# Second expert stage with results weighted per slot and added into the output by its scatters

**Profile.** One profiled execution on the slowest core, in us unless ns is written; L12 is line 12 of the kernel. 1 busy time (PEld: TensorE's weight loads), 2 busy tenths in 40 slices (PEclk: granted clock), 3 DMA queues, 4 the chain that ended last, 5 costly groups with the idle time before them and its releaser, 6 DMA issues.

```text
span 378.7 us, 8327 instructions
## 1 busy us (share of the span) xinstructions
PE 296.0 (78%) x2998; PEld 241.0 (64%) x2998; DVE 187.4 (49%) x580; ACT 112.3 (30%) x247; POOL 161.5 (43%) x184
## 2 busy tenths in 40 slices
PE   0191988896836899999898999998606899999930
PEld 0130454576833899999746878885402799999930
DVE  2127343657454243344132777755286455565615
ACT  1000000000161766767502332241102354454500
POOL 5777781101106455432233365544204376666330
PEclk9999999998556899999999999998555999999995
DMA  7500005992105856650030000000003776777217
GB/s 187 129 5 5 5 4 205 412 365 70 62 2 141 306 172 190 212 173 31 22 96 0 2 11 12 12 23 10 23 0 101 230 206 195 207 196 191 85 40 243
DMA packets 23045, 43.37 MB, mean 115 GB/s; under 512 B 5876, under 2 KB 13992, under 8 KB 23016
## 3 DMA queue, kind: packets, MB, share of 16 engines
q1 hardware_dynamic: 15208, 32.64, 27.6%
q0 software_dynamic: 5024, 8.07, 8.1%
q10 hardware_dynamic: 2784, 2.28, 2.0%
HBM read 36.87 MB, written 6.10 MB: 113 GB/s over the span
## 4 chain that ended last, share of the span: by engine, by line
PE 65%; POOL 12%; DVE 11%; issue 6%; DMA 4%; ACTq 0%; DVEq 0%; SPq 0%; ACT 0%; POOLq 0%
PE ps L618 61%; POOL w_space L540 8%; PE ps L621 4%; POOL w_space L525 2%; DMA w2a<-y_rows 1%; DVE ohr L1543 1%; DMA xg<-xn_rows,gid 1%; POOL rstd L531 1%; DMA w_space<-in_x,idx 1%; DMA y_rows<-ys,did 1%; POOL rstd L574 1%; POOL w_space L521 1%; DVE stats L1435 0%; DMA idx<-in_idx 0%; DVE xn L1322 0%
## 5 line engine op out<-in xcount | busy, mean ns | idle before, releaser
L618 PE MATMUL ps<-xgT,w_space 64*128 64x128 f32 x1092 | 71.1, 279 | 4.9 <-DVE xgT L1613 3.8
L618 PEld LDWEIGHTS ps<-xgT,w_space 64*128 64x128 f32 x1092 | 66.5, 191 | 8.6 <-DVE xgT L1613 4.0
L618 PE MATMUL ps<-w_space,hT 64*128 64x192 f32 x728 | 68.1, 328 | 2.6 <-DVE ys L1628 2.6
L565 POOL DMA_INDIRECT y_rows<-ys,did x38 | 37.4, 984 | 59.4 <-DVE ys L1628 59.1
L618 PEld LDWEIGHTS ps<-w_space,hT 64*128 64x128 f32 x728 | 59.1, 188 | 3.1 <-issue 3.1
L557 POOL DMA_INDIRECT xg<-xn_rows,gid x38 | 36.8, 969 | 45.7 <-DVE did L1563 29.2
L531 POOL TENSOR_TENSOR rstd<-var_eps,mhalf 128x1 f32<-128x1 f32 (+1 forms) x28 | 16.6, 594 | 43.9 <-DVE var_eps L1317 43.8
L540 POOL DMA_INDIRECT w_space<-in_x,idx x32 | 31.2, 975 | 9.5 <-issue 9.5
L1611 DVE COPY xgT<-ps 128x256 f32<-128x256 f32 x38 | 16.1, 425 | 37.7 <-PE ps L621 35.9
L1085 ACT ACTIVATE xT<-ps 96x512 f32<-96x512 f32 x4 | 2.4, 594 | 94.5 <-PE ps L621 94.5
L1106 ACT ACTIVATE hT<-ps,b1a 128x128 f32<-128x128 f32 x90 | 24.9, 378 | 11.4 <-PE ps L618 11.4
(11 more groups left out here) (190 smaller groups left out, 456.7 us busy)
## 6 DMA issues: line engine op xcount, KB each, us to landing
w_space<-in_w1b SPq DMA_DIRECT2D x23, 384.0 KB
w_space<-in_w1a SPq DMA_DIRECT2D x15, 576.0 KB, 3.9
w2a<-in_w2a SPq DMA_DIRECT2D x8, 576.0 KB, 8.0
w2b<-in_w2b SPq DMA_DIRECT2D x8, 384.0 KB, 12.1
xn_rows<-xn SPq DMA_DIRECT2D x16, 96.0 KB, 1.6
region<-bn_rows ACTq DMA_DIRECT2D x2, 384.0 KB, 4.2
b2a<-in_b2a SPq DMA_DIRECT2D x1, 768.0 KB, 15.2
w2a<-y_rows SPq DMA_DIRECT2D x4, 192.0 KB, 4.3
```

What stands on the lines that cost most here:

```text
L565: pool.indirect_dma_start(out=y_rows[k], out_offset=bass.IndirectOffsetOnAxis(did[k][:, j:j + 1], 0), in_=ys[:, j % 2, :], in_offset=None) ...
L618: return nc.tensor.matmul(o, l, r, start=start, stop=stop)
```

**Old kernel.**

| | us |
|---|---|
| time, median of 3 runs (lowest to highest) | 377.38 (377.12 to 381.79) |
| time of the profiled execution | 380.55 |
| its span in the trace | 378.7 |
| TensorE busy | 296.0 (78%) |
| GpSimd busy | 161.5 (43%) |
| VectorE busy | 187.4 (49%) |
| chain that ended last | PE 65%, POOL 12%, DVE 11%, issue 6%, DMA 4% |

**Computes.**

```python
h = h + _L1_attn_ref(...)
h = h + _L1_ffn_ref(_layernorm(h), router_w, w1, w2)

def _L1_ffn_ref(hidden_states, router_w, w1, w2):
    probs = softmax(flat @ router_w.T)
    topk_probs, topk_idx = jax.lax.top_k(probs, 2)
    running = 1 + 0.1 * (probs.sum(axis=0) - 1) + 0.01
    balanced = topk_probs / running[topk_idx]
    balanced = balanced / balanced.sum(axis=-1, keepdims=True)
    h = silu(einsum('th,eih->tei', flat, w1))        # 192 -> 512
    outs = einsum('tei,ehi->teh', h, w2)             # 512 -> 192
    sel = take_along_axis(outs, topk_idx[:, :, None], axis=1)
    return (sel * balanced[..., None]).sum(axis=1)
```

**Change tried.** The weights of the two results of a token are brought into slot order: `weight_columns` builds three bf16 parts of each weight on VectorE, `slot_weights` moves them to the slots by 16 matmuls and a reduction. VectorE multiplies each slot's result by its weights where it copied it before. The scatters of the second stage go to the output itself, with `compute_op=ALU.add`; each waits until the one before it has landed, since a token has rows in two slots. The residual rows `H` are written to the output during the routing, and the first scatter waits for them. Unused rows of a slot go to 128 spare rows behind the output (the tensor has `ROWS + P` rows). The loads of `y_rows[1]`, the sums at the end and the stores after them are gone. The first expert stage is as it was.

```diff
--- before.py
+++ after.py
@@ -106,10 +107,11 @@
     t = np.arange(T)
     row = (t % HALF) * TOKENS + (t // HALF) * P
     for k in range(2):
-        c[:, C_TOK + k * T:C_TOK + (k + 1) * T] = (k * ROWS + row[None, :]) // P
+        c[:, C_TOK + k * T:C_TOK + (k + 1) * T] = row[None, :] // P
         c[:, C_TOK + (2 + k) * T:C_TOK + (3 + k) * T] = p[:, None]
     c[:, C_ROW:C_ROW + NT1] = 2 * ROWS + np.arange(NT1) * P + p[:, None]
     c[:, C_DK] = P - 1 - p
+    c[:, C_SPARE] = ROWS + p
     return c
 
 
...
@@ -149,7 +151,7 @@
 
         xn_rows = [dram(f"xn_rows{k}", (ROWS, D)) for k in range(2)]
         bn_rows = dram("bn_rows", (2, 4 * D))
-        y_rows = [dram(f"y_rows{k}", (2 * ROWS + NT1 * P, D)) for k in range(2)]
+        y_rows = dram("y_rows", (2 * ROWS + NT0 * P, D))
 
 
         cst = sb("cst", [P, C_END])
...
@@ -268,7 +274,13 @@
         lsT = sb("lsT", [P, 2])
         dk = sb("dk", [P, HEADS])
         silu_table = sb("silu_table", [P, 1])
-        qk = w2a[:, :, :, :].rearrange("p e f d -> p (e f d)")
+        late = w2a[:, :, :, :].rearrange("p e f d -> p (e f d)")
+        AB = [tile_columns(hT[:, 0].rearrange("p c n -> p (c n)"), 0), tile_columns(late, 0)]
+        ABw = tile_columns(late, 2 * T * 3 * NT1 // 2)
+        wslot = sb("wslot", [P, NT1])
+        wcol = sb("wcol", [P, 2])
+        w16 = sb("w16", [P, 2, 2 * T], BF16)
+        wrest = sb("wrest", [P, 2, 2 * T])
 
         def over1(n):
             return place("late1", w1_space, P, n)
...
@@ -477,6 +487,11 @@
                     sp.wait_ge(ready, before + i + 1)
                     sp.dma_start(rows_of(xn_rows[k], t), xn[:, t, :]).then_inc(xrow_out, 16)
 
+                if k == 1:
+                    for t in range(0, T, 2):
+                        sp.dma_start(rows_of_two(out, t), H[:, t:t + 2, :]).then_inc(residual_out, 16)
+                    sp.dma_start(out[ROWS:ROWS + P, :], H[:, 0, :]).then_inc(residual_out, 16)
+
                 sp.wait_ge(texp_ready, k + 1)
                 n, F = ((NT0, F0), (NT1, F1))[k]
 
...
@@ -499,18 +514,10 @@
 
                 sp.wait_ge(m["put0"], 16 * ((n + 1) // 2))
                 sp.wait_ge(m["put1"], 16 * (n // 2))
-                dst = (back0, back1)[k]
-                for t in range(0, T, 2):
-                    if k == 0:
-                        sp.dma_start(dst[:, 0, t, :], rows_of(y_rows[k], t)).then_inc(back[k][t], 16)
-                    else:
-                        sp.dma_start(dst[:, 0, t:t + 2, :], rows_of_two(y_rows[k], t)).then_inc(back[k][t], 16)
-            for t in (0, 4):
-                sp.wait_ge(final, t + 2)
-                sp.dma_start(rows_of_two(out, t), H[:, t:t + 2, :]).then_inc(stored, 16)
-            sp.wait_ge(final, T - 1)
-            sp.dma_start(rows_of(out, T - 2), H[:, T - 2, :]).then_inc(stored, 16)
-            sp.wait_ge(stored, 16 * 3)
+                if k == 0:
+                    for t in range(0, T, 2):
+                        sp.dma_start(back0[:, 0, t, :], rows_of(y_rows, t)).then_inc(back[t], 16)
+            sp.wait_ge(residual_out, 16 * (T // 2 + 1))
 
 
         @block.gpsimd
...
@@ -562,10 +569,20 @@
                         if j == 0:
                             pool.wait_ge(map_ready, 2 * k + 2)
                         pool.wait_ge(m["y"], j + 1)
-                        pool.indirect_dma_start(out=y_rows[k],
-                                                out_offset=bass.IndirectOffsetOnAxis(did[k][:, j:j + 1], 0),
-                                                in_=ys[:, j % 2, :], in_offset=None
-                                                ).then_inc(m[f"put{j % 2}"], 16)
+                        if k == 0:
+                            pool.indirect_dma_start(out=y_rows,
+                                                    out_offset=bass.IndirectOffsetOnAxis(did[k][:, j:j + 1], 0),
+                                                    in_=ys[:, j % 2, :], in_offset=None
+                                                    ).then_inc(m[f"put{j % 2}"], 16)
+                        else:
+                            if j == 0:
+                                pool.wait_ge(residual_out, 16 * (T // 2 + 1))
+                            else:
+                                pool.wait_ge(m[f"put{(j - 1) % 2}"], 16 * ((j - 1) // 2 + 1))
+                            pool.indirect_dma_start(out=out,
+                                                    out_offset=bass.IndirectOffsetOnAxis(did[k][:, j:j + 1], 0),
+                                                    in_=ys[:, j % 2, :], in_offset=None, compute_op=ALU.add
+                                                    ).then_inc(m[f"put{j % 2}"], 16)
 
             root(0, 4, 2, 3)
             root(0, 6, 2, 4)
...
@@ -889,6 +906,14 @@
                                       w2s[half, b % 2, c * D:(c + 1) * D], c == 0, c == C - 1)
                     last.then_inc(m["down"], 1)
 
+                def slot_weights():
+
+                    pe.wait_ge(wcols_ready, 1)
+                    for i in range(2 * T):
+                        last = mm(bank(6, P, 3 * NT1), ohr[:, i, :], ABw[:, i], i == 0, i == 2 * T - 1)
+                    last.then_inc(wslot_done, 1)
+                    pe.wait_ge(wslot_ready, 1)
+
                 keep_warm(2, 3)
                 pe.wait_ge(texp_ready, k + 1)
 
...
@@ -900,6 +925,8 @@
                 for s in range(1, XB):
                     up(s, s, 0, s >= 2, ((s + 1) % XB, (s + 1) // XB))
                     xt((s + 1) % XB)
+                    if (k, s) == (1, 1):
+                        slot_weights()
                     down(s - 1, s - 1, s > 1)
                 with pe.Fori(0, (n - XB) // XB) as i:
                     for b in range(XB):
...
@@ -1217,15 +1239,6 @@
             batch_copy(T + 3)
             softmax_exp(1)
             mlp(1, ACT.Silu)
-            outputs_in(1)
-            for t in range(0, T, 2):
-                act.dma_start(back1[:, 1, t:t + 2, :], rows_of_two(y_rows[1], t, 1)).then_inc(back2[t], 16)
-            act.wait_ge(final, 4)
-            act.dma_start(rows_of_two(out, 2), H[:, 2:4, :]).then_inc(stored2, 16)
-            act.wait_ge(final, T)
-            act.dma_start(rows_of(out, T - 1), H[:, T - 1, :]).then_inc(stored2, 16)
-            act.wait_ge(stored2, 16 * 2)
-
 
         @block.vector
         def _(dve):
...
@@ -1547,20 +1560,39 @@
                 high, low, taken_slot = (bank(6, P, nt, a * nt) for a in range(3))
                 did_(v.tensor_copy(dmp[:, 0, 0:nt], low))
                 settle()
-                number = v.scalar_tensor_tensor(gid[k][:, 0:nt], high, float(P), dmp[:, 0, 0:nt], ALU.mult, ALU.add)
-                if k == 0:
-                    number.then_inc(map_ready, 1)
-                else:
-                    did_(number)
-                    settle()
-                    v.tensor_scalar(gid[k][:, 0:nt], gid[k][:, 0:nt], ROWS - 1, None, ALU.bitwise_and
-                                    ).then_inc(map_ready, 1)
+                v.scalar_tensor_tensor(gid[k][:, 0:nt], high, float(P), dmp[:, 0, 0:nt], ALU.mult, ALU.add
+                                       ).then_inc(map_ready, 1)
                 did_(v.scalar_tensor_tensor(dmp[:, 0, 0:nt], high, float(P), dmp[:, 0, 0:nt], ALU.mult, ALU.add))
                 did_(v.tensor_scalar(dmp[:, 1, 0:nt], taken_slot, -1.0, 1.0, ALU.mult, ALU.add))
                 settle()
-                did_(v.tensor_tensor(dmp[:, 1, 0:nt], dmp[:, 1, 0:nt], cst[:, C_ROW:C_ROW + nt], ALU.mult))
-                settle()
-                v.tensor_tensor(did[k][:, 0:nt], dmp[:, 1, 0:nt], dmp[:, 0, 0:nt], ALU.add).then_inc(map_ready, 1)
+                if k == 0:
+                    did_(v.tensor_tensor(dmp[:, 1, 0:nt], dmp[:, 1, 0:nt], cst[:, C_ROW:C_ROW + nt], ALU.mult))
+                    settle()
+                    v.tensor_tensor(did[k][:, 0:nt], dmp[:, 1, 0:nt], dmp[:, 0, 0:nt], ALU.add).then_inc(map_ready, 1)
+                else:
+                    v.scalar_tensor_tensor(did[k][:, 0:nt], dmp[:, 1, 0:nt], cst[:, C_SPARE:C_SPARE + 1],
+                                           dmp[:, 0, 0:nt], ALU.mult, ALU.add).then_inc(map_ready, 1)
+
+            def weight_columns():
+
+                w = pmax[:, 0:2, :].rearrange("p k t -> p (k t)")
+                did_(v.tensor_copy(w16[:, 0], w))
+                settle()
+                did_(v.tensor_tensor(wrest[:, 0], w, w16[:, 0], ALU.subtract))
+                settle()
+                did_(v.tensor_copy(w16[:, 1], wrest[:, 0]))
+                settle()
+                did_(v.tensor_tensor(wrest[:, 1], wrest[:, 0], w16[:, 1], ALU.subtract))
+                settle()
+                for a, part in enumerate((w, wrest[:, 0], wrest[:, 1])):
+                    last = v.tensor_tensor(ABw[:, :, a, :], AB[1][:, :, 2, :], spread(part, 2, [P, 2 * T, NT1]), ALU.mult)
+                last.then_inc(wcols_ready, 1)
+
+            def slot_weights():
+
```

(61 more changed lines are left out.)

**Effect.** Slower: a run takes 9.4% more time than it did.

| | before | after |
|---|---|---|
| time, median us (lowest to highest) | 377.75 (377.12 to 381.79) | 418.09 (412.3 to 426.24) |
| ratio, 95% interval | | 1.094 (1.078 to 1.110) |
| time of the profiled execution | 380.55 | 419.85 |
| its span | 378.7 | 418.0 |
| TensorE busy | 296.0 | 302.4 |

The kernel is slower, by 9.4%. Of the changed kernel's four executions the ratio takes only the two shorter ones, of 412.3 and 416.3 us (their mean TensorE clock was 0.91 and 0.90), and the traced one is among the two longer (0.845), so some microseconds of its 418.0 belong to that and not to the change.

What follows compares the result with a forecast made beforehand. It took TensorE to bound the second expert stage before, and the chain of landings after: 301.6 + 1.5 + 22 x 3.8 + 3.8 + 0.5 = 391, less 1.3 as a measured time, rounded to 389 us; range 368 to 412.

Steps and rivals of the forecast that it cites:

- the chain of waiting scatters: Second expert stage: each scatter waits until the one before has landed, so a slot can't be quicker than one landing; about 20 us.
- The step, 3.8 us with the semaphore: Second expert stage: an accumulating scatter takes 3.8 us beside the weight loads, so slots step by 3.8 instead of 2.90.
- The last scatter is itself the end, and the tail gives 11.0 us: End of the kernel: loads, sums and store after the last landing (367.7 to 378.7) go away, a gain of 11.0 us.
- The start, 1.5 us: Ahead of the start-up's second half: weight columns, three 0.54 us passes and four small ones, delay TensorE by 1.5 us.
- The upper end of the range: Second expert stage: 4.8 us for each scatter, giving 412 us.
- its 1.3 us off for a measured time: Whole kernel: the measured time is taken as 1.3 us less than the summed 391, so 389.7.
- the residual rows would go out off the path: Routing: the residual rows are written while the routing runs, off the path.
- The way named for the other side: Second stage: accumulating scatter stays near 2.33 us, TensorE sets the pace, end near 369 us; faster by over 2%: 0.32.

**Why the prediction came out as it did.**

The main cause of the measured 418.09 us against 377.75 is the wait of each scatter for the one before: it turns the landing time of a DMA (the time from its start until its data is in place) into the pace of 23 slots. With the wait taken out and the adding kept, on rows of their own, the kernel took 383.62 us, 1.007 of the kernel before in place of 1.094. With the wait alone, on plain scatters, it took 395.99 us, and with neither 377.56. Both together cost more than the two prices added, since the longer landing of an adding scatter (3.6 us in the median, against 2.8 for a plain one that waits) counts in full only where the next one waits for it. Going from plain to adding lengthened the step by 0.21 us without the wait (2.90 to 3.11) and by 0.79 us with it (3.83 to 4.62).

The prediction said slower, 389 us with a range up to 412; the direction was right, and so was the chain of waiting scatters as its cause. The sizes of its terms were not, nor was what it said of the kernel's end, and the range was missed by 6 us. In spans it forecast 391 where 418.0 came. The 27 us are in three terms.

- *The step, 3.8 us with the semaphore* (18.0 of the 27: 22 steps of 4.62 against 3.8). This is the step of the prediction that failed most. The landing alone took 3.6 us in the median and 3.84 in the mean, as much as the prediction gave to landing and semaphore together. What it had no room for is the time that GpSimd takes from the landing to the start of the next scatter: 0.78 us, the same with plain and with adding scatters. That the landing came out as the gathers' 3.6 is in part luck: theirs was read beside weight loads, and the adding scatter took 3.50 with nothing beside it. That TensorE no longer sets the pace was right: it waited 28.6 us for VectorE, which waited for a buffer.
- *The last scatter is itself the end, and the tail gives 11.0 us* (5.7 of the 27: the end came 10.0 us behind the last scatter's start, not 4.3). This step failed in its mechanism. GpSimd's program ends with a drain, an instruction that ran until 8.9 us after GpSimd was done with its last plain scatter, and 8.3 us after it was done with the last adding one (407.8 + 10.0 = 417.8, against 408.0 + 1.55). Before, it was over at 375.2 while loads, sums and stores ran to 378.7. So only 3.5 us of the tail were to be had, whatever the scatters cost; without the tail, with plain scatters and no waits, the kernel was 1.2% faster (interval 0.5 to 1.9%). The chain of waits of before could not show this, as it follows what ended last; the instructions of the program's last line did.
- *The start, 1.5 us* (3.3 of the 27: 4.8 measured). From the first gather to the first scatter it took 17.5 us against 13.9 before. In the three kernels whose scatters do not wait for one another, which have the weight columns too, it took 16.0 to 16.2, so about 2.2 us come with them, and 1.5 was too little. The rest is TensorE's clock at the first slot: 24 matmuls took 2.93 us at a granted clock of 0.50, the lower level (1.2 GHz), behind a stretch from 270 to 287 us in which TensorE was busy for 4.5 us; they took 1.61 at 1.00, the upper level, in the kernel with adding scatters and no waits. The kernel with plain scatters that wait had the same 17.5 us and the same 2.93; why the level was the lower one in these two, and not in the three others, was not tried. The first gather started 1.2 us later than before (288.9 against 287.7), and that is no price of the change: the kernel with plain scatters that wait runs the same instructions up to there, and had its first gather at 283.7 and its first scatter at 301.2, ahead of the old kernel's 301.6. Its mean granted clock over the first 270 us was 0.94, that of the changed kernel's trace 0.86. So two executions of the same instructions were 5.2 us apart at this point, and of the changed kernel's 418.0 us that much depends on the execution and not on the change.

The first slot's 24 matmuls in the chain of waits, in the changed kernel and in the kernel before:

```profile
295.36 2.93 PE ps L635 x24
```

```profile
294.06 1.61 PE ps L618 x24
```

The upper end of the range had 4.8 us for each step, more than the 4.62 that came. With the measured steps and landing and the prediction's other terms the sum is 301.6 + 1.5 + 101.6 + 3.5 + 0.5 = 408.7, or 407.4 with its 1.3 us off for a measured time, within the range. It is the end and the start that put the time outside it.

That the residual rows would go out off the path held: they were issued from 274.3 to 277.4, and the first scatter started at 306.4, 0.8 us after its own data were ready (305.6), as in the kernel before.

The way named for the other side was that an adding scatter stays near the plain one's 2.33 us; then TensorE would still set the pace and the kernel end near 369. The adding scatter did not stay there, and it would not have been enough: with plain scatters in the same chain the kernel took 395.99 us, at 3.83 us a step. At the end of the stage, with nothing beside it, a plain scatter landed 2.33 us after its start and an adding one 3.50 (the last landings in the chains of the two kernels that wait). GpSimd's own busy time is 0.6 us of the 1.2 longer (1.59 us against 0.99); what makes the rest was not taken apart. The Trainium skill, in "DMA: Bandwidth & Descriptors", section "Anatomy of one DMA — SWDGE (gpsimd) path", puts a DMA of GpSimd at about 2.0 us and the bytes over 436 GB/s, which makes an estimated 2.2 us for 96 KB. The plain scatter comes near that with 2.33 us; the adding one, of the same bytes, does not with 3.50. Even at 2.33 us in every link, an estimated step of 2.33 + 0.78 = 3.1 us would have been above the 2.90 of TensorE, and the end would have stayed at the drain.

The wait can't simply be dropped: a token's two rows are in two slots, and two adding scatters may meet on one row. The same page, section "Rules for kernel authors", says that an accumulate reads its destination and writes it later, so that another write landing in between is lost. No run here shows this; the kernels without waits gave every slot rows of its own.

**What to carry to other kernels.**

A DMA that was hidden has a price once the next one waits for it: landing plus the time until the issuing engine starts again, times the number of links. Compare that sum with the slot's pace before a chain of dependent DMAs replaces a short tail; here 22 links at 1.7 us more were set against a tail of 11.0 us, of which 3.5 were to be had. And before counting a tail as gain, look for what runs hidden under it, the ends of the other engines' programs above all: here one of them became the new end.

**What the runs showed of the hardware.**

- GpSimd's program closed with a drain that ended 8.9 us after GpSimd was done with its last plain scatter, in the three traces with plain scatters and no wait ahead of the end, hidden or not (8.3 us after the last adding one, in both traces with adding scatters). Counted from the last scatter's start it ended 9.9 us later with plain scatters and 9.8 with adding ones, so these traces do not say from which of the two it runs. With a wait for the landing put ahead, the drain moved behind the landing and kept its 8.9 us (368.3 to 377.2).
- An adding scatter of 128 rows of 768 bytes kept GpSimd busy for 1.59 us against 0.99 for a plain one. The Trainium skill, "Perfetto Trace Analysis", section "DMA Instruction — SWDGE (GPSIMD)", says that such an interval is the making of descriptors and not the transfer; the traces agree in that the landings came later than its end, at 3.50 and 2.33 us from the start.
- After a landing GpSimd took 0.78 us to start the next scatter; after VectorE's result it took 0.27 us in the trace of the plain scatters without waits (363.00 to 363.27 in the chain):

```profile
362.58 0.43 DVE ys L1663
363.00 0.27 issue
363.27 0.97 POOL y_own L581
```

- Plain scatters in the waiting chain mostly landed after 2.33 us at the end of the stage, and after 2.3 to 3.9 us while gathers and weight loads ran; how much each of these two adds was not taken apart.
